# Two of five engine programs written out in place of loops, in a two-layer graph network on one core

### What does this kernel compute?

```python
edge_index = stack([src, dst])
h = maximum(layernorm(x), 0)
# first layer
head, tail = h[src], h[dst]
gate = sigmoid(concat([head, relation_emb[edge_type]]) @ att_w + att_b)
aggr = segment_sum(gate * tail, src)
x = x + tanh(aggr @ W_w.T + W_b)
h = maximum(layernorm(x), 0)
# attention layer: 4 heads of 16
h_keys, h_queries, h_values = (grouped_lin(h, w) for w in (k_w, q_w, v_w))
W_k = lin(ssp(lin(edge_attr, wkn_w1, wkn_b1)), wkn_w2, wkn_b2)
keys_j = lin(W_k[:, None, :] * h_keys[dst], wkl_w, wkl_b)
alpha = segment_softmax(sum(h_queries[src] * keys_j, -1), src)
W_v = lin(ssp(lin(edge_attr, wvn_w1, wvn_b1)), wvn_w2, wvn_b2)
msg_j = alpha * lin(W_v[:, None, :] * h_values[dst], wvl_w, wvl_b)
out = lin(h, cen_w, cen_b) + segment_sum(msg_j, src)
return x + lin(ssp(out), out_w, out_b)
```

### Which lines change?

A second helper, `each`, calls the body of a pair 31 times with plain numbers, so the 31 pairs stand one after the other in the engine's program, and all waits and addresses are constants. GpSimd and TensorE use it in the sort, the adding and the attention layer. SyncE, ScalarE and VectorE keep `loop`. GpSimd's program in the adding lies in the branch that gathers again, which isn't taken with these inputs.

```diff
+def each(body):
+
+
+    for i in range(PAIRS):
+        body(i)
@@ sort: GpSimd
-                loop(pool, body)
+                each(body)
@@ sort: TensorE
-                loop(pe, body)
+                each(body)
```

### What did one profiled run look like?

The page is one execution under the profiler, slowest core; times in us unless marked ns, Lnnn a source line. Parts: engine busy times, 40 slices in busy tenths (PEclk is TensorE's granted clock), DMA queues, the critical chain, the costliest instruction groups (busy, mean ns, idle before and its releaser), DMA issues. The chain is left out here.

```text
span 5892.7 us, 80094 instructions
## 1 busy us (share of the span) xinstructions
PE 2716.8 (46%) x21110; PEld 1689.6 (29%) x21111; DVE 3902.4 (66%) x9123; ACT 2765.1 (47%) x5413; POOL 3265.3 (55%) x3388
## 2 busy tenths in 40 slices
PE   7645555555555555554388822222222222222223
PEld 7423333333333333332288711111111111111112
DVE  9866667677766777776499836666666666666652
ACT  3244444444444445444222335555555555555542
POOL 0145555566655666665630066666666666666653
PEclk8555555555555555555577755555555555555555
DMA  5111212122211212211287643333333333333321
GB/s 64 55 54 60 69 62 70 58 70 64 72 60 60 71 63 71 71 63 65 63 167 147 86 106 110 109 110 110 110 110 110 109 110 110 110 110 110 110 78 27
DMA packets 691304, 505.28 MB, mean 86 GB/s; under 512 B 588445, under 2 KB 605213, under 8 KB 691108
## 3 DMA queue, kind: packets, MB, share of 16 engines
q1 hardware_dynamic: 573012, 246.99, 18.1%
q0 software_dynamic: 108736, 196.93, 11.6%
q10 hardware_dynamic: 9360, 59.56, 2.5%
HBM read 289.96 MB, written 213.26 MB: 85 GB/s over the span
## 5 line engine op out<-in xcount | busy, mean ns | idle before, releaser
L625 POOL DMA_INDIRECT records<-rec,place x1612 | 1557.7, 966 | 1358.2 <-issue 450.5
L1395 POOL DMA_INDIRECT got_a<-kv_table,idx_a x1612 | 1528.2, 948 | 743.7 <-issue 722.9
L860 DVE SCALAR_TENSOR_TENSOR same_before<-p_src,src_f,before 128x128 bf16<-128x128 f32 x1612 | 775.3, 535 | 1.1 <-issue 1.1
L668 PE MATMUL p_src<-fields,select 3*128 3x512 bf16 x434 | 248.3, 572 | 730.6 <-DVE same_before L860 551.3
L807 DVE TENSOR_TENSOR picked<-p_look,hi_hot 128x392 f32<-128x392 f32 x434 | 231.6, 534 | 496.8 <-remote 496.8
L1559 DVE TENSOR_TENSOR prod<-got_a,wide 128x1664 f32<-128x1664 f32 x62 | 117.0, 1888 | 654.8 <-DMA got_a<-kv_table,idx_a 358.2
L1420 PE MATMUL p_a<-relu,w_t 128*128 128x512 f32 x248 | 229.0, 1027 | 622.5 <-issue 412.2
L1416 PE MATMUL p_z<-attr_t,w_t 128*128 128x512 f32 x248 | 219.0, 987 | 590.8 <-issue 494.7
L711 ACT ACTIVATE lo_away<-p_lo,minus_number 128x512 bf16<-128x512 f32 x434 | 289.3, 667 | 425.8 <-remote 353.5
L708 ACT COPY table<-p_place 128x49 f32<-128x49 f32 x434 | 91.5, 211 | 779.1 <-issue 543.8
L643 PE MATMUL p_look<-table_low,lo_hot_t 128*128 128x98 bf16 x1612 | 410.2, 281 | 0.0
(11 more groups left out here) (377 smaller groups left out, 8303.0 us busy)
## 6 DMA issues: line engine op xcount, KB each, us to landing
sums<-packed_a ACTq DMA_DIRECT2D x62, 936.0 KB
q_starts<-zero_q SPq DMA_DIRECT2D x62, 884.0 KB
rec_r<-records SPq DMA_DIRECT2D x124, 442.0 KB
qin<-q_starts SPq DMA_DIRECT2D x62, 884.0 KB
attr_a<-records SPq DMA_DIRECT2D x62, 442.0 KB
records<-rec,place POOLq DMA_INDIRECT x1612
got_a<-kv_table,idx_a POOLq DMA_INDIRECT x1612
stage<-in_edge_attr SPq DMA_DIRECT2D x61, 416.0 KB
```

What stands on the lines that cost most here:

```text
L625: nc.gpsimd.indirect_dma_start(k.records, bass.IndirectOffsetOnAxis(ap=place[b][:, t:t + 1], axis=0), rec[b][:, t, :], None).then_inc(s_se ...
L668: nc.tensor.matmul(p_src[:, 0:m * P], k.select[:, NODE, :], rows, start=True, stop=True).then_inc(s_src, 1)
L860: last = v.scalar_tensor_tensor(same_before[:, first:first + j + 1, :].rearrange("p g e -> p (g e)"), p_src[:, 0:(j + 1) * P], k.src_f[:, ...
L1395: nc.gpsimd.indirect_dma_start(got[b][:, t, :], None, k.kv_table, bass.IndirectOffsetOnAxis(ap=idx[b][:, t:t + 1], axis=0)).then_inc(s_got ...
```

### How fast was the old version?

| what | value |
|---|---|
| median of 3 runs (lowest to highest) | 4995.1 us (4994.8 to 4996.32) |
| span of the profiled execution | 5892.7 us |
| busy: VectorE, GpSimd, ScalarE, TensorE | 66%, 55%, 47%, 46% |
| PE busy in the stretch 1000 to 2000 us (in the sort), granted clock | 539.81 us, 0.50 |
| PE busy in the stretch 3400 to 4500 us (in the attention layer), granted clock | 314.33 us, 0.50 |

### Did it help?

Run time stayed within half a per cent, down by 0.13%.

The changed kernel takes 4987.9 us (median of 20 runs, 4984.2 to 4992.7), the kernel before 4994.6 us (20 runs beside them, 4991.1 to 4996.3). The ratio is 0.9987, with a 95% interval from 0.9981 to 0.9993: 6.7 us faster, where 204 us had been forecast.

What follows compares the result with a forecast made beforehand. GpSimd was taken to set the attention layer's pace; 180 us there and 60 us in the sort made 240 us of span, times 0.85 about 204 us off 4995.1 us: 4790 us, range 4640 to 4960 us.

Steps and rivals of the forecast that it cites:

- GpSimd's gap of 8 us: Attention layer: GpSimd idle 8.3 us per pair, read as its loop's jump back; 240 us of span, 180 us taken.
- The second limit: Attention layer: TensorE's transposes of p_w end 3.9 us after the last gather; 4 us per pair (120 us) safe.
- The sort's 60 us from TensorE: Sort, a pair taking 82 us: 2 us per pair gained from TensorE's turn and constant waits, 60 us.
- TensorE's late p_src: Sort: p_src takes 4.79 us, 3.6 us after the ranks it needed, so TensorE itself seems late in places.
- the 7 us stops of ScalarE: Sort: ScalarE stands still 7 to 8 us where TensorE seems late; its loop stays.
- nothing there: First layer's adding: held by VectorE, about 92% busy, so no gain; GpSimd's loop there does not run.
- The scaling by 0.85: Whole kernel: span 5892.7 us against 4995.1 us measured, so 240 us of span counted as about 204 us of time.
- The strongest way to the other side: Sort and adding: fetching TensorE's long program costs 4 us more per pair, GpSimd's gap stays; 5205 us, likelier 5100 us.

### Why was the prediction wrong?

**The main cause.** The kernel became 6.7 us faster and not 204 us, since GpSimd's idle time of 8.3 us per pair, which the forecast wanted to take away by writing the loop out, wasn't there in the executions that were timed. What was gained lies in TensorE's program of the first layer's adding: with that program alone written out the kernel took 7.5 us less. The forecast rested on a trace in which GpSimd stood idle 8.3 us between two pairs of the attention layer and the sort's pair took 82 us. That trace was of a disturbed execution: the same program profiled again has a span of 4987.8 us and not 5892.7 us, the turn of GpSimd's loop costs 0.08 us at most, and a pair of the attention layer costs 65.3 us in an execution without a profile (the layer made 10 pairs longer, all loops kept, took 653.1 us more). In the undisturbed kernel GpSimd already issues its 1612 scatters and 1612 gathers one behind the other: 1552 us busy and 466 us in gaps of 0.3 us within the 2072 us of scatters, 1527 us and 489 us within the 2017 us of gathers. Busy time and these gaps together are 4034 us of 4988 us. How the programs of the other engines, or GpSimd's own, are written can't shorten a stream that has no hole.

**GpSimd's gap of 8 us, 240 us of span, of which 180 were counted.** The prediction read the gap as the cost of the loop's jump back, which goes when the loop is written out. Wrong, and this is the step that failed. The gap was there in the first trace, 30 times, at a nearly constant length and always between two pairs, so it looked like a cost of the jump. But the loop jumps back only 28 times; the gap stood as well at the way into the loop (8.3 us) and out of it (9.0 us). And the jump itself is in that trace: 0.05 us long, 15 us before the gap. In the gap GpSimd stood in its wait for TensorE's transposes of p_w, which ended 3.0 to 5.1 us after they are shown as done, at all 30 borders. In the second trace the same wait ended before GpSimd had run out of gathers. With GpSimd's three programs written out alone the time was 4990.5 us against 4990.2 us. A stable length and a plausible place prove nothing where the span as a whole doesn't agree with the time.

**The second limit, TensorE's transposes of p_w at the gap.** The prediction said that GpSimd's next gathers and VectorE's product wait for these transposes, so that only 4 of the 8 us would be safe. Right as a relation, and in the first trace it was the whole gap and not a second limit; without effect on the time. GpSimd's next gathers do wait for them, but in the undisturbed trace of before that wait ended GpSimd's idle time in 2 chunks, 0.6 us in all, and in the one after in 22 chunks, 6.7 us in all. VectorE's product waits for the gathers in all 62 chunks (567.5 us after the change): GpSimd is the late one.

**The sort's 60 us from TensorE.** The prediction took 2 us per pair of the sort from TensorE's turn and waits. Wrong: with TensorE's three programs written out the scatters of the sort took 2073.2 us from first to last, against 2071.8 us before. TensorE's late p_src, and the 7 us stops of ScalarE, belong to the same trace. In the second one VectorE is busy 901 us of the 1000 us from 1000 to 2000 us, where the first had 697 us:

```profile
1000.00:2000.00 1000.00, 697.78 (x6193) 409.90 (x6190) 901.16 (x3327) 612.85 (x1805) 759.32 (x790) 0.50 0.26 85
```

(columns: stretch, us, then busy us of PE, PEld, DVE, ACT and POOL, granted clock, DMA share, GB/s). In the trace after, VectorE takes 64.6 to 66 us from one turn to the next (64.6 from 1054.31 to 1118.93 us), not 82 us, and GpSimd's scatters of a pair take 52 x 1.26 = 65.5 us at their spacing. So these two engines hold the sort together, and TensorE doesn't.

**The first layer's adding: "nothing there".** The prediction held that VectorE sets the pace there and that nothing could be gained. Wrong, and it is where the gain came from. With TensorE's program written out in the adding alone, the kernel was 7.5 us faster (ratio 0.9983, 0.9974 to 0.9992); with all of TensorE's, 6.9 us (0.9986). VectorE is busy 93% there, and I took that for a pace that TensorE couldn't touch, but it still waited 9.1 us in 17 chunks for TensorE's matmuls to free a buffer. Written out, that is 1.8 us. The traces point at the turn: the idle time at the head of a pair fell by 0.51 us, the turn's own instructions take 0.48 us there, and the load of the words with the block numbers, behind the turn, stayed at 1.7 us. No run separates the turn from the counting of waits in registers. That load of 1.7 us per pair is still there; whether loading the words earlier would gain anything wasn't tried.

**The scaling by 0.85, the ratio of time to span.** Wrong in kind. The span was 898 us over the time, and I spread this evenly over all durations. But the durations of single instructions agreed in both traces of before (a gather takes 948 ns in the mean in the first, 947 ns in the second), and no engine was busy more than 24 us longer; nearly all of the 905 us lay in idle time. A stretch that is all idle time in one place isn't scaled, it is doubted. The trace carried a second sign: many waits ended by "remote", a releaser that isn't seen. It held 29,226 semaphore updates, and the second trace of the same program 76,993.

**What stretched the first trace.** Not shown. It isn't the loops: before itself profiled again, and four kernels that keep the loops of TensorE, of GpSimd or of both in some or all stages, had spans within 3 us of their times. The Trainium skill, "NOTIFIC — the notification-queue block", in its section on overflow, says that a full queue of the block that writes trace records can drop records, or in another mode stall the engine that produces them. The lost updates would fit the dropping, and a signal of TensorE that arrives 3.0 to 5.1 us late would fit stalls, which is another mode; no run here tests either.

**The strongest way to the other side, 5205 us.** The prediction's worst case was that fetching TensorE's long program would hold it up 4 us more per pair in the sort and the adding, and that GpSimd's gap would prove to be a wait for TensorE that stays. The gap was such a wait, but only in the disturbed execution, and the 4 us didn't come. TensorE's instructions were fetched in much greater volume, as the queues of the two traces show (second trace of before, then after; queue, packets, MB, share of 16 engines):

```profile
q8 instruction: 24, 0.39, 0.0%
```

```profile
q8 instruction: 171, 2.80, 0.3%
```

2.4 MB more on queue 8, and no stage slower by more than 3 us, not even the adding, where the DMA share is 0.54 to 0.95 in the trace after. With TensorE alone written out that queue had the same 171 packets, with GpSimd alone 24, so it is TensorE's.

### What carries over to other kernels?

Before any gap is priced, compare the span of the profile with the time of the runs. In the seven other traces here they agree within 6 us; where they differ as in the first, by 898 us, the idle time in that trace can't be priced: profile again, or argue from busy times and from their sum on the engine that streams. Here GpSimd's 3224 transfers at 1.25 us each make 4030 us. The disturbed trace has 949 us outside its two streams, so about 16 of the 4995 us were left for gaps of that engine, and not 240. (An estimate; with the 899 us that the second trace has outside them it is 66.)

Before a gap is put down to a jump, look for the jump's own row and count the gaps against the turns. And a loop's turn was worth writing out here only where another engine waited behind it: TensorE's 0.5 us per pair in the adding gave 7 us, and VectorE's 3 us per pair in the sort, taken away, turned into a wait for the scatters and gave 7 of 85 us.

### What did the runs show of the hardware?

A turn of a hardware loop cost GpSimd 0.08 us at most in the attention layer, TensorE 0.48 us in the adding, and VectorE 3.0 us in the sort (28 gaps for 28 jumps, 84.2 us in all):

```profile
L847 DVE TENSOR_TENSOR table_rest<-table x434: 199/211/258, 220.6 to 2229.3; 128x49 f32<-128x49 f32 x145
its engine sat idle before it (us, times) until:
  issue: 84.2, 28
```

VectorE's difference goes with the fetching of instructions. In the second trace of before, queue 14 brings five packets of instructions per pair of the sort, and in each of the 28 gaps one of them starts 0.92 to 1.31 us after VectorE's last work. From 2830 us on, where the attention layer lies, it brings 7 in all. For TensorE's turn no fetch is seen: queue 8 brings nothing from 2340 to 2696 us, in the middle of the adding. When VectorE's sort was written out, queue 14 brought fewer packets of instructions than in the changed kernel, although the program had become longer: 115 packets and 0.94 MB against 200 and 1.63 MB.

```profile
q14 instruction: 115, 0.94, 0.1%
```

When GpSimd's programs were written out alone, it brought more, 199 against 172. So VectorE's loop in the sort fetched its body anew in its turns, and GpSimd's short loop did not. The Trainium skill, "Runtime: NRT & Kernel Launch", section "Instruction fetch mechanics", says that a taken branch whose target isn't in the small window held by the engine makes it wait for a fetch of that page; the packets and VectorE's 3.0 us agree with it. It adds that this is a reason to unroll, and here the measurement bounds that: 85 us of such waits were worth 7 us.
